# Padding rows ahead of each expert's region, late tiles laid out from the end, first tile taken from two units

## The chip, the cores and the metric

One core of one Trainium2 chip runs the whole kernel. The metric is the device time of one execution in microseconds (us). Times inside the profile are counted from the first instruction of one profiled execution, its span.

## What is computed

There are 1024 tokens of 128 features, in four batches of 256. A first layer mixes three small two-layer networks for each batch (one of them chosen by a label), weighted by a softmax gate that is taken from the batch's first token. A second layer is a mixture of eight experts: each token goes to its two best experts, weighted by a softmax over the two logits, and an expert is `(silu(x W1) * (x W3)) W2`, with `x` multiplied by the weight first.

```python
    # first layer, per batch
    eo = relu(x @ wi[label]) @ wo[label]; s0, s1 = two shared networks of the same form
    w = softmax(relu(concat(eo[:, 0], s0[:, 0], s1[:, 0]) @ g1) @ g2)
    y = eo * w[0] + s0 * w[1] + s1 * w[2]
    # second layer
    logits = y @ Wg + bg
    topv, topi = top_k(logits, 2); w = softmax(topv)
    for e in range(8):
        xs = y[..., None, :] * w[..., None]
        h = silu(xs @ W1[e]) * (xs @ W3[e])
        out += where(topi == e, h @ W2[e], 0).sum(over the two choices)
    return x + out
```

## The kernel before

**The first stage** goes over four units (u = 0 to 3), one batch each. TensorE multiplies a unit up (`up`, three matmuls for one product, because values are split into a high and a low part), down in two halves of 128 tokens (`down(u, q, h)`, network q, half h), and takes the gate from the first tokens (`gate_hidden`, `gate_logits`). VectorE (DVE) answers with `gate_input`, `gate_spread`, `gate_max`, `gate_weights`, and `combine(u)` makes `yT`, the unit's output. `route(u)` on TensorE gives the logits and the tokens back; `choose(u)` on VectorE takes the two best experts; `ranks(u)` on TensorE counts each pair's place among the pairs of its expert; `slots(u)` on VectorE turns that into a row number. Then `scatter(u)` on GpSimd (POOL) issues four indirect DMAs, which write a unit's 512 pairs (row, pair number, weight) into `slot_rows` in HBM, where each expert has a region of its own.

**The second stage** goes over tiles of 128 rows. A tile's rows belong to one expert; it is loaded by SyncE (`load_tile`), transposed on TensorE (`transpose_x`), split into high and low part by ScalarE (`slot_x_hi`) and VectorE (`slot_x_lo`), multiplied up (`slot_up`, U1 for W1 and U3 for W3, three matmuls each), passed through Silu on ScalarE (`silu`) and multiplied on VectorE (`gated_hidden`, whose result is called hid here), transposed (`transpose_h`), multiplied down (`slot_down`), copied (`copy_y`) and scattered to `pair_out` by GpSimd (`store_pairs`). `step(j)` on each engine does what the engine has to do while tile j is under way: on TensorE it transposes a later tile, finishes tile j-1 and j-2 and multiplies tile j+1 up. Tiles 0 to 3 are the head (written out), the others run in a loop, and this execution has 20 tiles.

**The join of the two stages** is what the change is about. Which expert a tile belongs to and where its rows start stand in a table (`tile_exp`, `tile_row`), which VectorE works out on one partition. The first five tiles (EARLY) are full tiles known from the first three units: `early_full`, `early_experts`, `early_rows` (L715 to L734) run in unit 3 before `gate(3)`, and SyncE loads those tiles when unit 2's scatter has landed. TensorE transposes tiles 0 and 1 before `route(3)` (L1133 to L1135), with twenty filling matmuls ahead of them (L1132). The late tiles (5 to 19) need the totals over all units: `early_used`, `late_count`, `late_past`, `late_experts`, `late_rows` (L736 to L807) are spread between the head's steps on VectorE. Each expert's rows fill its region from the front, so its last tile is partly empty; `pad_slots` (L243) writes 128 padding rows behind each expert's last row, when the totals are known, with eight DMAs (six on SyncE, two on ScalarE), and the late tiles are loaded after these have landed. The weights of a pair come from Exp on ScalarE (`pair_exp_of`) and three steps on VectorE (`pair_weights`); behind the last of them ScalarE changes its table to Silu (L568).

Every engine takes its instructions in the written order; the engines meet by semaphores, such as `s_tab` (steps of the table), `s_rows_out` (scatters that have landed), `s_sxc` (low part of a tile ready), `s_mul` (hid ready). On one engine, `link` makes the next instruction wait for the one before it.

## Time and profile before

| what | value |
|---|---|
| device time, median of 3 runs | 134.11 us (132.25 to 134.4) |
| device time of the profiled execution | 132.68 us |
| its span | 130.8 us |
| mean granted TensorE clock | 0.961 |
| busy in the span: TensorE, VectorE, ScalarE, GpSimd | 86%, 46%, 50%, 43% |

The rows further below are in us from the span's start. The first number is the start, the second the length; in brackets stands how long the engine was idle before, and who ended that. Matmul ends are modelled, so distances are best taken from start to start.

### The profile page before, as it was taken

Reading aid. Unit: us, or ns where it says so; the run is one execution under the profiler, and the core shown is the slowest. Engines: PE = TensorE matmul, PEld = TensorE weight load, DVE = VectorE, ACT = ScalarE, POOL = GpSimd, SP = SyncE. Lnnn points to the kernel's source line nnn. Section 1 sums busy time; section 2 is a strip of 40 time slices with the busy share of each in tenths; the row PEclk is TensorE's granted clock in tenths of the full one; section 3 lists DMA queues with packets and bytes.
Section 4 is the critical chain, followed back from the end, with each engine's and each line's share of the span. In section 5 each row is a group of like instructions: output and inputs, shape, how many; then the busy total and the mean of one; then the engine's idle time right before and its main releaser. Section 6 shows DMA issues by size and latency. Waiting matters only on the chain.

```text
span 130.8 us, 2992 instructions
## 1 busy us (share of the span) xinstructions
PE 112.1 (86%) x854; PEld 101.6 (78%) x855; DVE 60.3 (46%) x221; ACT 65.7 (50%) x139; POOL 55.9 (43%) x71
## 2 busy tenths in 40 slices
PE   6898999999999899888985999999999999991000
PEld 6798999999999799766873998888999888890000
DVE  0500367525755634676980555333345543440063
ACT  3584578867845840177532654564556445530000
POOL 6230740389178758905833333332443333446000
PEclk9999999999999999999999999999999999999555
DMA  4999999999302001222422222111112000001373
GB/s 88 311 283 334 368 363 379 382 316 298 106 21 66 1 21 57 62 55 70 116 81 65 67 63 60 27 29 23 41 39 56 32 20 25 20 23 45 93 279 122
DMA packets 18434, 16.04 MB, mean 123 GB/s; under 512 B 2272, under 2 KB 14565, under 8 KB 18418
## 3 DMA queue, kind: packets, MB, share of 16 engines
q1 hardware_dynamic: 16976, 13.57, 34.1%
q0 software_dynamic: 1152, 2.13, 5.1%
q8 instruction: 9, 0.15, 0.4%
q10 hardware_dynamic: 290, 0.14, 0.4%
q14 instruction: 7, 0.06, 0.2%
HBM read 12.57 MB, written 3.52 MB: 123 GB/s over the span
## 4 chain that ended last, share of the span: by engine, by line
PE 61%; DMA 13%; DVE 10%; issue 5%; ACT 4%; POOL 3%; SPq 2%; POOLq 0%
PE cond_out L951 12%; PE bank L1072 6%; PE small L1081 5%; PE bank L1081 5%; PE cond_out L895 5%; PE cond_out L893 5%; PE cond_out L894 5%; PE bank L893 4%; DMA wi_raw<-slot_rows 3%; DMA wi_raw<-pair_out 3%; PE bank L894 3%; PE bank L895 3%; DMA wi_raw<-in_L_cond_swi 3%; POOL slot_rows L406 2%; DMA slot_rows<-rows,slot_u 2%
## 5 line engine op out<-in xcount | busy, mean ns | idle before, releaser
L441 POOL DMA_INDIRECT pair_out<-y_sb,pair_no x20 | 19.7, 983 | 35.2 <-DVE y_sb L825 32.8
L951 PE MATMUL cond_out<-h_sb,wo_sb 128*128 128x128 f32 x192 | 24.6, 279 | 0.3 <-ACT h_sb L481 0.3
L406 POOL DMA_INDIRECT slot_rows<-rows,slot_u x16 | 16.2, 1011 | 19.5 <-DVE slot_u L698 15.9
L951 PEld LDWEIGHTS cond_out<-h_sb,wo_sb 128*128 128x128 f32 x192 | 22.7, 192 | 0.7 <-issue 0.5
L549 ACT ACTIVATE h_sb<-cond_out,wi_raw 128x512 f32<-128x512 f32 x20 | 13.7, 686 | 18.1 <-PE cond_out L895 18.1
L893 PE MATMUL cond_out<-w_hi,slot_xlo 128*128 x40 | 17.5, 437 | 0.0
L811 DVE TENSOR_TENSOR slot_xlo<-tokens_ps,slot_xhi 128x128 fp32r<-128x128 f32 x18 | 5.2, 289 | 24.3 <-ACT slot_xhi L545 24.3
L481 ACT ACTIVATE h_sb<-bank 128x512 f32<-128x512 f32 x22 | 13.0, 598 | 6.0 <-PE bank L895 5.3
L895 PE MATMUL cond_out<-w_hi,slot_xhi 128*128 x40 | 15.8, 396 | 0.0
L894 PE MATMUL cond_out<-w_lo,slot_xhi 128*128 x40 | 15.7, 391 | 0.0
L817 DVE SCALAR_TENSOR_TENSOR h_sb<-cond_out,wi_raw,h_sb 128x512 f32<-128x512 f32 x20 | 14.8, 740 | 0.0
L553 ACT ACTIVATE h_sb<-bank 128x512 f32<-128x512 f32 x20 | 11.9, 597 | 5.1 <-PE bank L1072 5.0
L893 PE MATMUL bank<-xT_hi,wi_lo 128*128 128x256 f32 x44 | 13.5, 308 | 0.8 <-DVE wi_lo L615 0.7
L1072 PE MATMUL bank<-wg_ident,h_sb 128*128 128x128 f32 x80 | 12.2, 274 | 0.4 <-issue 0.4
L894 PE MATMUL bank<-xT_lo,wi_hi 128*128 128x256 f32 x44 | 12.4, 282 | 0.0
L895 PE MATMUL bank<-xT_hi,wi_hi 128*128 128x256 f32 x44 | 12.4, 282 | 0.0
L1072 PEld LDWEIGHTS bank<-wg_ident,h_sb 128*128 128x128 f32 x80 | 9.2, 141 | 2.3 <-DVE h_sb L817 0.8
L1081 PE MATMUL small<-w_sb,h_sb 128*128 x80 | 10.7, 276 | 0.0
L1081 PE MATMUL bank<-w_sb,h_sb 128*128 x80 | 10.6, 275 | 0.0
L1081 PEld LDWEIGHTS small<-w_sb,h_sb 128*128 128x128 f32 x80 | 9.7, 192 | 0.1
L1081 PEld LDWEIGHTS bank<-w_sb,h_sb 128*128 128x128 f32 x80 | 9.7, 192 | 0.0
L415 POOL TENSOR_TENSOR w_lo<-w_raw,w_hi 128x1024 fp32r<-128x1024 f32 x4 | 9.5, 2368 | 0.1
(129 smaller groups left out, 180.0 us busy)
## 6 DMA issues: line engine op xcount, KB each, us to landing
w_raw<-in_L_ffn_W SPq DMA_DIRECT2D x16, 256.0 KB, 4.9
w_sb<-in_L_ffn_W SPq DMA_DIRECT2D x8, 256.0 KB, 5.8
wi_raw<-slot_rows SPq DMA_DIRECT2D x20, 66.0 KB, 1.9
wi_raw<-in_L_cond_wi SPq DMA_DIRECT2D x4, 256.0 KB, 4.5
wo_sb<-in_L_cond_wo SPq DMA_DIRECT2D x4, 256.0 KB, 5.7
wi_raw<-pair_out SPq DMA_DIRECT2D x4, 256.0 KB, 3.9
wi_raw<-in_L_cond_swi SPq DMA_DIRECT2D x2, 256.0 KB, 3.5
wo_sb<-in_L_cond_swo SPq DMA_DIRECT2D x2, 256.0 KB, 4.2
```

The source lines that it names most:

```text
L406: pool.indirect_dma_start(slot_rows[:, :], bass.IndirectOffsetOnAxis(slot_u[:, r:r + 1], 0), rows[:, r, :], None).then_inc(s_rows_out[u == ...
L441: pool.indirect_dma_start(pair_out[:, :], bass.IndirectOffsetOnAxis(pair_no[:, j % STEPS:j % STEPS + 1], 0), y_sb[:, j % OUTS, :], None, b ...
L481: A(h_sb[:, q, p * KP * S:(p + 1) * KP * S], hidden_bank(g)[:, :], ACT.Relu).then_inc(s_relu, 1)
L549: A(act1[:, p, :], u1_ps[p], ACT.Silu, scale=slot_x[:, i, D + 1:D + 2]).then_inc(s_silu, 1)
L553: A(hidT[:, p, :], hT_ps[:, :], ACT.Copy).then_inc(s_hTc, 1)
L817: V.scalar_tensor_tensor(hid[:, p, :], u3_ps[p], slot_x[:, i, D + 1:D + 2], act1[:, p, :], ALU.mult, ALU.mult).then_inc(s_mul, 1)
L893: mm(o, lhs[1], rhs[0], start=start, stop=False)
L894: mm(o, lhs[0], rhs[1], start=False, stop=False)
L895: return mm(o, lhs[0], rhs[0], start=False, stop=stop)
L951: ins = mm(o, wo_sb[:, wi_of(u, q), k, :], h_sb[:, q, k * S + h * P:k * S + (h + 1) * P], start=(k == 0), stop=(k == KC - 1))
L1072: ins = tr(hT_ps[:, k * P:(k + 1) * P], hid[:, p, k * P:(k + 1) * P], ident[:, :])
L1081: ins = mm(y_ps[p][:, 0:D], hidT[:, p, k * P:(k + 1) * P], w, start=(k == 0), stop=(k == KC - 1))
```

## The change

The 128 padding rows stand now in front of each expert's rows, at a place that is known in advance: two DMAs (eight regions, and 256 rows at the end) write them behind the weight loads, and the eight late ones are gone. Late tiles are laid out backwards from an expert's last row, so that the first late tile of an expert reaches into its padding, or into rows that an early tile has already done (those are done twice, with the same result). One full tile (FIRST) is taken from the totals over units 0 and 1 (`first_full`, `first_past`, `first_table`), and four (NEXT) from three units. Tile 0's load waits for the scatters of units 0 and 1 alone. On TensorE the second half of `down(3)`, which stood ahead of the tiles, goes behind the first halves and the transposition of tile 0, U1 of tile 0 stands ahead of `route(3)` and U3 behind it, tile 1's transposition follows, and ten filling matmuls are left of twenty. VectorE combines unit 3 in two halves. The last unit's weights come from Silu of the difference of the two logits, divided by it: two steps on GpSimd (`last_gap`), one on ScalarE, a reciprocal on VectorE, two more on GpSimd (`last_pair_weights`); the Silu table is loaded behind the last gate's Exp. `w13_lo` of expert 7 goes from GpSimd to VectorE.

```diff
-    SLOT_ROWS = E * REGION + P
+    SLOT_ROWS = E * REGION + 2 * P
+    FIRST = 1
+    NEXT = EARLY - FIRST
...
-        def pad_slots(eng, experts):
...
+            sp.wait_ge(s_pad, 2)
...
+            sp.dma_start(in_front, pad[:, :].unsqueeze(1).to_broadcast([P, E, ROW])).then_inc(s_fill, 16)
+            sp.dma_start(at_end, pad[:, :].unsqueeze(1).to_broadcast([P, 2, ROW])).then_inc(s_fill, 16)
...
             sp.wait_ge(s_tab, 2)
-            first_rows = [row_of(j) for j in range(EARLY - 1)]
-            sp.wait_ge(s_rows_out[0], 16 * TOPK * TPB * (NU - 1))
-            for j in range(EARLY):
-                load_tile(0, j, first_rows[j] if j < len(first_rows) else None)
-            pad_slots(sp, range(SP_PADS))
+            r = row_of(0)
+            sp.wait_ge(s_rows_out[0], 16 * TOPK * TPB * (NU - 2))
+            load_tile(0, 0, r)
+            sp.wait_ge(s_tab, 4)
+            next_rows = [row_of(j) for j in range(FIRST, EARLY)]
+            sp.wait_ge(s_rows_out[1], 16 * TOPK * TPB)
+            for j in range(FIRST, EARLY):
+                load_tile(0, j, next_rows[j - FIRST])
+            sp.wait_ge(s_fill, 32)
             sp.wait_ge(s_tab, 5)
             late_row = row_of(EARLY)
-            used = count_used(sp)
-            sp.wait_ge(s_fill, 16 * (E + 1))
-            sp.wait_ge(s_rows_out[1], 16 * TOPK * TPB)
+            sp.wait_ge(s_rows_out[2], 16 * TOPK * TPB)
             for j in range(EARLY, STEPS):
                 load_tile(0, j, late_row if j == EARLY else None)
+            used = count_used(sp)
...
+            def last_gap():
+                pool.wait_ge(s_top, TPB * NU)
+                link(pool.tensor_tensor(gap[:, :], top_v[:, :, 1], top_v[:, :, 0], ALU.subtract))
+                pool.tensor_scalar(gap[:, :], gap[:, :], -1e-12, None, ALU.min).then_inc(s_gap, 1)
+            def last_pair_weights():
+                w = weight_of_pair[:, NT - TPB:, :]
+                pool.wait_ge(s_rex, TPB * NU)
+                pool.wait_ge(s_grec, 1)
+                link(pool.tensor_tensor(w[:, :, 1], exp2[:, :], denom[:, :], ALU.mult))
+                link(pool.tensor_scalar(w[:, :, 0], w[:, :, 1], -1.0, 1.0, ALU.mult, ALU.add))
...
             slot_x_hi(0, 0)
+            gate_exp_of(NU - 1)
+            A(silu_first[:, :], f32(xT_hi[:, 0:1]), ACT.Silu)
+            silu(0, 0, 0)
             slot_x_hi(1, 1)
             rows_of(NU - 1)
-            pair_exp_of(NU - 1)
-            A(gate_sum[:, :], gate_sum[:, :], ACT.Silu)
+            last_pair_silu()
+            slot_x_hi(2, 0)
...
-            combine(NU - 1)
+            gate_input(NU - 1)
+            early_used()
+            gate_spread(NU - 1)
             slot_x_lo(0, 0)
+            gate_max(NU - 1)
+            gate_weights(NU - 1)
+            combine_half(NU - 1, 0)
+            combine_half(NU - 1, 1)
+            choose(NU - 1)
             slot_x_lo(1, 1)
-            choose(NU - 1)
             count_choices(NU - 1)
-            pair_weights(NU - 1)
+            gap_reciprocal()
             slots(NU - 1)
-            padding_rows()
+            late_totals()
             step(0, 0)
-            early_used()
             late_count()
+            late_start()
+            late_past()
             step(0, 1)
-            late_past()
+            late_rows()
             late_experts()
             step(0, 2)
-            late_rows()
...
-            warm(20)
-            transpose_x(0, 0, 0)
+            down(NU - 1, 0, 1, 0, 2)
+            gate_hidden(NU - 1)
+            down(NU - 1, 0, 1, 2, KC)
+            gate_logits(NU - 1)
+            down(NU - 1, 1, 1)
...
+            down(NU - 1, CHOSEN, 1)
...
+            slot_up(0, 0, expert[0], U1)
+            route(NU - 1)
+            slot_up(0, 0, expert[0], U3)
             transpose_x(1, 0, 1)
-            route(NU - 1)
...
-            slot_up(0, 0, expert[0])
+            warm(10, u1_ps[1])
             ranks(NU - 1)
```

TensorE around the last routing, before: from the gate's logits of unit 3 (L972) over the table's first read (L1056), the filling matmuls (L907), the transpositions of tiles 0 and 1 (L1053) and the routing (L981) to tile 0's multiplication (L893).

```order
L972 MATMUL small<-g_sb,gate_hid 128x3 [waits slots_ready,gate_hidden_spread]
L951 MATMUL cond_out<-h_sb,wo_sb 128x128 x4
L1056 TENSOR_LOAD tile_exp [waits tile_table_ready]
L1056 ISA x2
L907 MATMUL bank<-ones_bf 128x128 x20
L1053 MATMUL bank<-wg_ident,wi_raw 128x128 [waits tile_loaded0]
L1053 MATMUL bank<-wg_ident,wi_raw 128x128 [waits tile_loaded1]
L981 MATMUL tokens_ps<-wg_ident,yT 128x136 [waits rows_copied,yT_ready]
L981 MATMUL tokens_ps<-wg_ident,yT 128x136
L893 ISA [waits w2_loaded,slot_x_lo_ready,w13_lo_ready_gpsimd,w13_lo_ready_vector]
L893 MATMUL cond_out<-w_hi,slot_xlo 128x512
L894 REGISTER_ALU
```

The same place now, from the gate's logits (L1072) to the routing (L1081); L993 to L995 in it are U1 of tile 0.

```order
L1072 MATMUL small<-g_sb,gate_hid 128x3 [waits slots_ready,gate_hidden_spread]
L1051 MATMUL cond_out<-h_sb,wo_sb 128x128 x4
L1161 TENSOR_LOAD tile_exp [waits tile_table_ready]
L1161 ISA x2
L1051 MATMUL cond_out<-h_sb,wo_sb 128x128 x4
L993 ISA [waits w2_loaded,slot_x_lo_ready,w13_lo_ready_gpsimd,w13_lo_ready_vector]
L993 MATMUL cond_out<-w_hi,slot_xlo 128x512
L994 REGISTER_ALU
L994 MATMUL cond_out<-w_lo,slot_xhi 128x512
L995 MATMUL cond_out<-w_hi,slot_xhi 128x512
L1081 MATMUL tokens_ps<-wg_ident,yT 128x136 [waits rows_copied,yT_ready]
L1081 MATMUL tokens_ps<-wg_ident,yT 128x136
```

Two groups of down matmuls and U1 stand now between the gate's logits and the routing, and neither the filling matmuls nor a wait for tile 1.

VectorE around the last routing, before: from the combination of unit 3 (`yT`) over the low parts of tiles 0 and 1 (L811) and the choice of experts to the first two steps of the weights (L685, L686).

```order
L650 TENSOR_SCALAR yT<-cond_out,gate_w 128x256 [waits routing_product_done,cond_down_done,dve_step]
L652 SCALAR_TENSOR_TENSOR yT<-cond_out,gate_w,yT 128x256 [waits dve_step] x2
L811 TENSOR_TENSOR slot_xlo<-bank,slot_xhi 128x128 [waits slot_x_hi_ready] x2
L662 TENSOR_TENSOR logits<-tokens_ps,bg_sb 128x16 [waits route_exp_ready,routing_product_done]
L666 MAX top_v<-logits 128x8 [waits logits_ready]
L666 MAX top_v<-logits 128x8
L669 MAX_INDEX top_i<-top_v,logits 128x8 [waits top_values_ready]
L669 MAX_INDEX top_i<-top_v,logits 128x8
L674 TENSOR_TENSOR chosen<-small,top_i 128x32 [waits dve_step]
L679 TENSOR_REDUCE prior<-chosen 128x8 [waits chosen_ready]
L685 TENSOR_SCALAR denom<-exp 128x2 [waits route_exp_ready]
L686 RECIPROCAL rows<-denom 128x2 [waits dve_step]
```

The same place now.

```order
L682 TENSOR_SCALAR yT<-cond_out,gate_w 128x128 [waits routing_product_done,dve_step]
L684 SCALAR_TENSOR_TENSOR yT<-cond_out,gate_w,yT 128x128 [waits dve_step] x2
L682 TENSOR_SCALAR yT<-cond_out,gate_w 128x128 [waits cond_down_done,dve_step]
L684 SCALAR_TENSOR_TENSOR yT<-cond_out,gate_w,yT 128x128 [waits dve_step] x2
L714 TENSOR_TENSOR logits<-tokens_ps,bg_sb 128x16 [waits route_exp_ready,routing_product_done]
L718 MAX top_v<-logits 128x8 [waits logits_ready]
L718 MAX top_v<-logits 128x8
L721 MAX_INDEX top_i<-top_v,logits 128x8 [waits top_values_ready]
L721 MAX_INDEX top_i<-top_v,logits 128x8
L726 TENSOR_TENSOR chosen<-small,top_i 128x32 [waits dve_step]
L905 TENSOR_TENSOR slot_xlo<-bank,slot_xhi 128x128 [waits slot_x_hi_ready]
L731 TENSOR_REDUCE prior<-chosen 128x8 [waits chosen_ready]
```

The combination has six steps in place of three, tile 0's low part is gone from here (it stands ahead of the gate's maximum), and tile 1's stands behind the choice.

VectorE in the head, before: from hid of tile 0 (L817) over tile 2's low part and five steps of the table to hid of tile 1 and tile 3's low part.

```order
L817 SCALAR_TENSOR_TENSOR h_sb<-cond_out,wi_raw,h_sb 128x512 [waits slot_up_done]
L811 TENSOR_TENSOR slot_xlo<-tokens_ps,slot_xhi 128x128 [waits slot_x_hi_ready]
L738 TENSOR_SCALAR tl_ahead<-tl_cum 1x8
L739 TENSOR_TENSOR tl_used<-tl_ahead 1x8 [waits dve_step]
L741 SCALAR_TENSOR_TENSOR tl_late<-tl_ahead,tile_start 1x18
L786 TENSOR_TENSOR tl_cmp<-bank,full_tiles 1x64 [waits dve_step]
L788 TENSOR_REDUCE tl_all<-tl_cmp 1x8 [waits dve_step]
L815 COPY pair_no<-wi_raw 128x1 [waits silu_ready,dve_step]
L817 SCALAR_TENSOR_TENSOR h_sb<-cond_out,wi_raw,h_sb 128x512 [waits slot_up_done]
L811 TENSOR_TENSOR slot_xlo<-tokens_ps,slot_xhi 128x128 [waits slot_x_hi_ready]
```

The same place now, from hid of tile 0 to hid of tile 1.

```order
L911 SCALAR_TENSOR_TENSOR h_sb<-cond_out,wi_raw,h_sb 128x512 [waits slot_up_done]
L905 TENSOR_TENSOR slot_xlo<-tokens_ps,slot_xhi 128x128 [waits slot_x_hi_ready]
L875 TENSOR_TENSOR tl_cmp<-tl_tot,full_tiles 1x64
L877 TENSOR_REDUCE tl_all<-tl_cmp 1x8 [waits dve_step]
L880 TENSOR_TENSOR tl_left<-tl_all,tl_used 1x8 [waits dve_step]
L881 SCALAR_TENSOR_TENSOR tl_start<-tl_left,tl_tot 1x8 [waits dve_step]
L887 SCALAR_TENSOR_TENSOR tl_skip<-tl_start,tl_tot 1x8 [waits dve_step]
L754 TENSOR_TENSOR tl_pre<-upto,tl_left 1x64
L755 TENSOR_REDUCE tl_cum<-tl_pre 1x8 [waits dve_step]
L759 TENSOR_TENSOR tl_past<-tl_cum,tile_no 1x144 [waits dve_step]
L909 COPY pair_no<-wi_raw 128x1 [waits silu_ready,dve_step]
L911 SCALAR_TENSOR_TENSOR h_sb<-cond_out,wi_raw,h_sb 128x512 [waits slot_up_done]
```

Eight steps of the table stand between the two in place of five; fewer are left for the places behind tile 1.

## Rows read from the trace of the kernel before

**Rows 1.** Page, part 2: the granted clock of TensorE in 40 equal slices, in tenths.

```profile
PEclk9999999999999999999999999999999999999555
```

**Rows 2.** The chain that ended last, in order of time: start, us, what.

```profile
50.68 2.39 DMA slot_rows<-rows,slot_u
...
58.01 1.28 ACT L568
...
68.56 2.49 DMA wi_raw<-slot_rows
```

**Rows 3.** Timeline of TensorE from 45 to 85 us.

```profile
48.17 2.94 PE L951 MATMUL cond_out<-h_sb,wo_sb 128*128 128x128 f32 x24
50.96 0.73 PE L965 MATMUL tokens_ps<-gate_in,g_sb 128*128 128x1 f32 x6
...
52.52 0.28 PE L972 MATMUL small<-g_sb,gate_hid 128*128 128x3 f32 x2
...
55.89 0.33 PE L1053 MATMUL bank<-wg_ident,wi_raw 128*128 128x128 f32 x1 [0.35 <-DMA wi_raw<-slot_rows]
56.05 0.64 PE L981 MATMUL tokens_ps<-wg_ident,yT 128*128 128x136 f32 x4
56.49 0.49 PE L893 MATMUL cond_out<-w_hi,slot_xlo 128*128 x1
...
57.28 0.40 PE L893 MATMUL cond_out<-w_hi,slot_xlo 128*128 x1
...
63.17 0.27 PE L1053 MATMUL tokens_ps<-wg_ident,wi_raw 128*128 128x128 f32 x1
...
66.56 0.63 PE L1072 MATMUL bank<-wg_ident,h_sb 128*128 128x128 f32 x4 [0.41 <-issue]
...
71.09 0.33 PE L1053 MATMUL tokens_ps<-wg_ident,wi_raw 128*128 128x128 f32 x1 [1.61 <-DMA wi_raw<-slot_rows]
```

**Rows 4.** Timeline of VectorE (DVE) from 45 to 85 us.

```profile
48.28 0.21 DVE L717 SCALAR_TENSOR_TENSOR tl_cmp<-small,full_tiles 1x64 f32<-1x64 f32 x1 [2.01 <-PE small L1003]
...
50.30 0.14 DVE L627 COPY gate_in<-cond_out 128x3 f32<-128x3 f32 x1
51.72 0.29 DVE L631 TENSOR_SCALAR gate_hid<-tokens_ps 128x128 f32<-128x128 f32 x1 [1.28 <-PE tokens_ps L965]
...
53.90 0.48 DVE L650 TENSOR_SCALAR yT<-cond_out,gate_w 128x256 f32<-128x256 f32 x1
54.42 1.00 DVE L652 SCALAR_TENSOR_TENSOR yT<-cond_out,gate_w,yT 128x256 f32<-128x256 f32 x2
...
56.77 0.17 DVE L662 TENSOR_TENSOR logits<-tokens_ps,bg_sb 128x16 f32<-128x16 f32 x1
...
57.88 0.38 DVE L679 TENSOR_REDUCE prior<-chosen 128x8 bf16<-128x128 bf16 x1
...
59.02 0.19 DVE L698 TENSOR_REDUCE slot_u<-picked 128x4 uint32<-128x32 f32 x1
...
60.19 0.74 DVE L817 SCALAR_TENSOR_TENSOR h_sb<-cond_out,wi_raw,h_sb 128x512 f32<-128x512 f32 x1
60.84 0.28 DVE L811 TENSOR_TENSOR slot_xlo<-tokens_ps,slot_xhi 128x128 fp32r<-128x128 f32 x1
```

**Rows 5.** Timeline of GpSimd (POOL) from 26 to 85 us.

```profile
36.09 1.36 POOL L406 DMA_INDIRECT slot_rows<-rows,slot_u  x1 [2.78 <-DVE slot_u L698]
...
63.85 0.97 POOL L406 DMA_INDIRECT slot_rows<-rows,slot_u  x1 [0.30 <-issue]
64.85 0.74 POOL L411 TENSOR_TENSOR x_tok<-rows,x_tok 128x256 f32<-128x256 f32 x1
```

**Rows 6.** Timeline of ScalarE, from 45 to 85 us, and of VectorE, from 26 to 45 us.

```profile
56.26 0.28 ACT L545 ACTIVATE slot_xhi<-bank 128x128 fp32r<-128x128 f32 x1 [0.40 <-PE bank L1053]
56.97 0.66 ACT L491 ACTIVATE rows<-tokens_ps 128x256 f32<-128x256 f32 x2 [0.44 <-DVE logits L662]
...
35.37 2.35 DVE L619 TENSOR_TENSOR w_lo<-w_raw,w_hi 128x1024 fp32r<-128x1024 f32 x2
```

More of the change, by code:

```diff
@@ L936, in up, with down @@
                 ins.then_inc(s_up, 1)
-            def down(u, q, h):
+            def down(u, q, h, first=0, last=KC):
                 if h == 0:
@@ L1038, in _ @@
                 up(u, CHOSEN, 1)
-                down(u, 0, 0)
                 if u == NU - 1:
```

221 lines of the change are left out of this document (151 added, 70 removed).

## Prediction

> **What bounds the kernel now.** I read four views in this order: the granted clock on the page, the chain that ended last, and then the timelines of TensorE, VectorE, GpSimd and ScalarE over the join of the two stages. The reader should first see that the clock is full from the first slice to the 37th and falls only when TensorE has run out of work [rows 1]; so the clock takes nothing before the end. The chain then shows that TensorE carries both stages, and that it leaves TensorE between 50 and 71 us: over unit 2's scatter and its landing, the table load of ScalarE, and the load of tile 5, issued at 68.56 and 2.49 long [rows 2]. TensorE shows the two places where this costs time. `route(3)` starts at 56.05, behind the transposition of tile 1 at 55.89, which waited for a load, though `yT` was ready at 54.42 + 1.00 = 55.42 [rows 3, 4]. And tile 5's transposition at 71.09 has 1.61 us of idle time ahead of it, ended by a load [rows 3]. From there the tile loop runs without such waits, so whatever brings that transposition forward brings the end forward by as much. I therefore follow one moment: **the transposition of tile 5, now at 71.09.**
>
> **The gate and the routing.** Ahead of `gate_hidden(3)` stand now three groups of down products and half of a fourth, where four stood. Three groups take 50.96 - 48.17 = 2.79, one 0.93 [rows 3], so half a group, 0.47, goes; the transposition of tile 0 comes in, at most 0.33 by its length [rows 3], and I take 0.2. `gate_hidden` starts at 50.96 - 0.47 + 0.2 = 50.7. VectorE has to be ready by then: its early table took ten steps in 50.30 - 48.28 = 2.02, 0.2 each [rows 4], and three steps and `w13_lo` of expert 7 come in front. That is 1.17 (half of the 2.35 for two) [rows 6], but it lies before the totals, which move ahead by a group of products (0.93); the thirteen steps end at about 50.0, and `gate_input` still waits for the down products. So this edit costs nothing as long as the first halves end later than 50.0.
>
> The gate's logits started 52.52 - 50.96 = 1.56 behind `gate_hidden`, because a group of products lay between. Now it is the spread that sets them: 51.72 - 50.96 = 0.76, and 0.29 long [rows 3, 4], so 50.7 + 1.1 = 51.8. The combination follows 53.90 - 52.52 = 1.38 later [rows 3, 4], at 53.2. It was three steps of 0.52 and becomes six of half the size. Pure size would give 0.26 each, no gain from size 0.52; a step of 128x128 is 0.28 long and waits 0.04 for its link [rows 4], and I take 0.34, near that row. Six make 2.0 (1.6 to 3.1), so `yT` ends at 55.2. The second halves of the products, which are the cover for this order, end at 51.8 + 0.1 + 2 x 0.93 = 53.8, before the fourth step needs them; U1 of tile 0 (57.28 - 56.49 = 0.79 [rows 3]) fits behind them, to 54.6. `route(3)` starts at 55.25, **0.8 earlier**: 0.6 of it because tile 1 no longer stands ahead, the rest from the gate.
>
> **From the routing to hid of tile 1.** The logits follow 0.72 behind the routing, at 56.0, and the choice is done 1.1 later [rows 3, 4]. But tile 1's transposition comes behind the routing (0.44) and U3 (0.79), at 56.5, its high part 0.37 later and 0.28 long [rows 3, 6], and on ScalarE `rows_of(3)` is queued behind it: 57.1 + 0.66 = 57.8, where it ended at 57.63 before [rows 6]. Nothing is gained there, except that the table load of 1.28 [rows 2] no longer follows. On VectorE come tile 1's low part to 57.45, the count (0.38 [rows 4]), a reciprocal and the two steps of `slots`, about 0.2 each: slots at 58.4 instead of 59.02 + 0.19 = 59.21. One copy of the totals, and hid of tile 0 starts at 58.65 instead of 60.19 [rows 4], its Silu done long before.
>
> Behind it, tile 2's low part and eight table steps stand ahead of hid of tile 1. The low part ends 0.93 behind hid's start (60.84 + 0.28 - 60.19 [rows 4]), the eight steps take 8 x 0.2 and 0.15 more for the one of 144 elements, 1.75: hid of tile 1 at 61.4, tile 3's low part at 62.3, and TensorE's step 2 at 62.35 instead of 63.17 [rows 3]. VectorE is what TensorE waits for here. Step 2 took 66.56 - 63.17 = 3.39 with 0.41 of idle time, and step 3 ended at 71.09 - 1.61 = 69.48, 2.92 later [rows 3]. With these TensorE is ready for tile 5 at 68.65, without the 0.41 at 68.25.
>
> **Tile 5.** Its load needs the last scatter. The four steps on GpSimd are not in the trace in this size; the nearest row is 128x256 at 0.74 [rows 5], so each lies between nothing and 0.74 plus a link. I take 0.3, link included, since the size is 128x2. The first two start behind the best values, at 56.5, and end ahead of `rows_of(3)`, which hides them; Silu of the difference ends at 57.8 + 0.25, and the last two make it 58.7. From the end of the slots to the start of the fourth indirect DMA it took 63.85 - 59.21 = 4.64 [rows 4, 5], so 63.3; landing 2.39 later at 65.7, and a tile load of 2.49 with 0.2 of issue [rows 2] gives 68.4. The eight padding writes are gone from this path; the two that replace them stand behind the weight loads, some 20 us before tile 5's load waits for them, and that distance hides them. If it did not, tile 5 would wait, and nothing else.
>
> Here a rule of the Trainium skill speaks against the change. The trace has an indirect DMA of 1.36 where its neighbours take 0.97, and it started at 36.09, inside the 2.35 of two VectorE subtractions with both inputs in SBUF [rows 5, 6]. The Trainium skill, "SBUF — State Buffer" (SBUF: two separate sides), says that VectorE and GpSimd share a pair of ports as an exclusive lock, and that such an instruction of the one blocks the other for its whole length. With the 0.4 of the row added to each, the four steps would put tile 5 at about 69.3, and the saving would be 1.8.
>
> **The sum.** Tile 5 is there at 68.4, TensorE at 68.25 to 68.65: I take 68.45, so 71.09 - 68.45 = 2.65 us are saved. The loop, its 20 tiles and the end stay as they are; the last tile of an expert is now full, which may cost its scatter 0.1. The profiled execution took 132.68, 1.88 more than its span: 132.68 - 2.65 = 130.0. The median of the runs, 134.11, lies 1.43 above that execution; from it the same saving gives 131.5. I forecast the middle, **130.7**. With six steps of 0.26, no idle time in step 3 and GpSimd steps at nothing, the saving would be 3.6; with steps of 0.52 and dearer GpSimd steps 1.5. The forecast's own range is 129.3 to 131.9.
>
> **The rivals.** *GpSimd becomes the bound.* If each of its four steps costs as much as the row of 0.74 with a link, 1.0, then Silu can start at 58.5 and ends at 58.75, the last two steps at 60.75, and tile 5 comes 4.64 + 2.39 + 2.7 later, at 70.5: 0.6 saved, 132.1 from its own time. For it: the steps now stand in a row over three engines, with four handovers; against it: their size.
>
> *VectorE becomes the bound of the head.* Eight table steps at 0.35 instead of 0.2, or a late copy of the totals, put hid of tile 1 1.2 later, and all steps with it: 1.4 saved, 131.3. For it: VectorE is in front of TensorE at 62.3 already; against: ten such steps took 0.2 each.
>
> *The first tile does not come early.* If tile 0's load stood behind the padding writes, U1 would move behind the routing: 0.8 lost on TensorE, 1.9 saved, 130.8. Against it: unit 1's scatter began at 36.09 [rows 5], and tile 0 is needed at about 50.
>
> *The clock falls, and the kernel gets slower.* Ten of twenty filling matmuls are gone, and TensorE waits between U1 and the routing (about 0.7) and around it. If the granted clock fell to 1.2 GHz there, the products of the 13 us from 55 to 68 would take up to twice as long: up to 143. It turns slower by over 2% when more than 5.3 us of them (2.65 saved and 2.7) run at the low level. Against it: 1.61 us of idle time ahead of tile 5 left the clock at 2.4 GHz [rows 1, 3], and no wait of the sum is as long. The Trainium skill, "TensorE: Matmul & The Clock Gate" (HAM oscillation — how this bites in real kernels), says that a loop whose waits are long enough falls back to half clock in every round; the rows show waits of this kernel that are not.
>
> **How the numbers follow.** Forecast 0.72, GpSimd 0.09, VectorE 0.08, first tile late 0.03, clock 0.08. Two per cent, about what a measurement of this kernel can tell from no change, are 2.7 us, almost the saving itself: of the 0.72 I give 0.40 to more than that, and 0.32 to less. With the middle three cases, 0.52 lie within 2%, and 0.08 are slower. The range leaves out the clock and the ends of the unknown costs: 129.0 to 133.2.
>
> **What would show it.** In the profile after, the routing of unit 3 starts near 55.25, hid of tile 0 near 58.65, TensorE's step 2 near 62.3, tile 5's transposition near 68.4 with almost no idle time ahead, and the loop keeps its pace. The four GpSimd steps show their length at last. It is wrong if `gate_hidden(3)` waits for VectorE past 51, if the last scatter starts no earlier than before, if tile 5's transposition still waits over 1 us for its load, or if the granted clock dips between 54 and 68 us.

## The result, and the profile after

| kernel | median us | runs |
|---|---|---|
| before | 133.75 (132.25 to 134.9) | 20 |
| changed | 131.26 (130.57 to 132.2) | 20 |

The ratio is 0.9844, with a 95% interval of 0.9819 to 0.9869: 2.1 us (1.8 to 2.4) faster, under 2%. The ratio leaves out four slow runs of the kernel before, over 1.5% above its fastest, so it shows less than the 2.5 us between the two medians. The profiled execution took 131.49, its span 129.7. The forecast was 130.7, and 0.52 for "within 2%".

The granted clock of TensorE, part 2 of the profile's page [rows 1 before]: it is full until TensorE runs out of work, so the one rival in which the kernel gets slower didn't come.

```profile
PEclk9999999999999999999999999999999999999655
```

The timeline of TensorE, with the places of [rows 3]. L1103 are the totals, L1065 `gate_hidden`, L1081 `route(2)` and `route(3)`, L1158 the transposition of a tile (here tiles 2, 4 and 5):

```profile
35.43 2.84 PE L1051 MATMUL cond_out<-h_sb,wo_sb 128*128 128x128 f32 x24
38.20 0.17 PE L1103 MATMUL small<-prior,ones_bf 128*1 128x8 bf16 x1
...
39.29 0.73 PE L1065 MATMUL tokens_ps<-gate_in,g_sb 128*128 128x1 f32 x6
...
43.82 0.73 PE L1081 MATMUL tokens_ps<-wg_ident,yT 128*128 128x136 f32 x4 [0.25 <-DVE yT L700]
...
51.48 0.75 PE L1065 MATMUL tokens_ps<-gate_in,g_sb 128*128 128x1 f32 x6
...
56.48 0.73 PE L1081 MATMUL tokens_ps<-wg_ident,yT 128*128 128x136 f32 x4 [0.81 <-DVE yT L684]
...
60.02 0.27 PE L1158 MATMUL tokens_ps<-wg_ident,wi_raw 128*128 128x128 f32 x1
...
63.66 0.33 PE L1158 MATMUL tokens_ps<-wg_ident,wi_raw 128*128 128x128 f32 x1 [0.52 <-DVE slot_xlo L905]
...
66.64 0.63 PE L1177 MATMUL bank<-wg_ident,h_sb 128*128 128x128 f32 x4
...
69.40 0.27 PE L1158 MATMUL tokens_ps<-wg_ident,wi_raw 128*128 128x128 f32 x1
```

Three things are to be seen. Tile 5's transposition at 69.40 has no idle time ahead, where 1.61 stood. `route(3)` waits 0.81 for `yT`, no longer for a tile. And unit 2 has something new: the totals of two units stand between the third and the fourth group of its down products, so that four groups take 39.29 - 35.43 = 3.86.

The timeline of VectorE [rows 4 before]: the six half steps of the combination, the slots, hid of tile 0, tile 2's low part, hid of tile 1.

```profile
54.14 0.35 DVE L682 TENSOR_SCALAR yT<-cond_out,gate_w 128x128 f32<-128x128 f32 x1
54.53 0.74 DVE L684 SCALAR_TENSOR_TENSOR yT<-cond_out,gate_w,yT 128x128 f32<-128x128 f32 x2
55.30 0.35 DVE L682 TENSOR_SCALAR yT<-cond_out,gate_w 128x128 f32<-128x128 f32 x1
55.69 0.74 DVE L684 SCALAR_TENSOR_TENSOR yT<-cond_out,gate_w,yT 128x128 f32<-128x128 f32 x2
...
59.18 0.19 DVE L750 TENSOR_REDUCE slot_u<-picked 128x4 uint32<-128x32 f32 x1
...
59.55 0.74 DVE L911 SCALAR_TENSOR_TENSOR h_sb<-cond_out,wi_raw,h_sb 128x512 f32<-128x512 f32 x1
60.64 0.29 DVE L905 TENSOR_TENSOR slot_xlo<-tokens_ps,slot_xhi 128x128 fp32r<-128x128 f32 x1 [0.35 <-ACT slot_xhi L573]
...
62.67 0.74 DVE L911 SCALAR_TENSOR_TENSOR h_sb<-cond_out,wi_raw,h_sb 128x512 f32<-128x512 f32 x1
```

The combination takes 55.69 + 0.74 - 54.14 = 2.29 where three whole steps took 1.52 [rows 4]. Behind hid of tile 0, VectorE waits 0.35 for tile 2, whose transposition (60.02) stands behind U1 of tile 1.

The timeline of GpSimd [rows 5 before]: the four new steps show their length, and the last scatter its first and fourth indirect DMA.

```profile
57.77 0.19 POOL L410 TENSOR_TENSOR gap<-top_v 128x2 f32<-128x2 f32 x1 [3.00 <-DVE top_v L718]
58.06 0.23 POOL L411 TENSOR_SCALAR gap<-gap 128x2 f32<-128x2 f32 x1
59.19 0.20 POOL L417 TENSOR_TENSOR rows<-exp,denom 128x2 f32<-128x2 f32 x1 [0.90 <-DVE denom L707]
59.47 0.20 POOL L418 TENSOR_SCALAR rows<-rows 128x2 f32<-128x2 f32 x1
60.19 1.07 POOL L428 DMA_INDIRECT slot_rows<-rows,slot_u  x1 [0.52 <-POOL rows L418]
...
64.10 0.96 POOL L428 DMA_INDIRECT slot_rows<-rows,slot_u  x1 [0.30 <-issue]
```

The chain that ended last, at its end: the last scatter, a piece that waited for nothing in the profile, and the first load of the pairs.

```profile
117.83 2.35 DMA pair_out<-y_sb,pair_no
120.25 0.44 issue
120.69 3.56 DMA wi_raw<-pair_out
```

**Distances between fixed places.** The first product of the profile after started at 6.22, of the profile before at 5.66, and in the repeat of the changed kernel (a0 below) at 5.20: that belongs to an execution. So the table takes distances from start to start, all read from the timelines: `gate_hidden` of unit 1 to that of unit 3, from there to `route(3)`, to tile 5's transposition, to the DMA of the last scatter, and to the issue of the first load of the pairs. All names but before and after are experiments, told below.

| profile | gate 1 to gate 3 | gate 3 to route(3) | route(3) to tile 5 | tile 5 to last scatter | last scatter to pairs |
|---|---|---|---|---|---|
| before | 24.28 | 5.09 | 15.04 | 48.41 | 2.34 |
| b0 (before again) | 24.28 | 5.60 | 15.08 | 48.30 | 2.34 |
| pad | 24.27 | 6.27 | 13.70 | 48.29 | 2.87 |
| pad2 | 24.29 | 4.87 | 13.62 | 48.41 | 2.87 |
| after | 24.22 | 5.00 | 12.92 | 48.43 | 2.86 |
| a0 (after again) | 24.21 | 5.00 | 12.85 | 48.40 | 2.86 |
| expw | 24.22 | 5.01 | 14.36 | 48.41 | 2.93 |
| tot | 24.11 | 5.01 | 12.83 | 48.41 | 2.86 |
| t2 | 24.21 | 5.01 | 12.48 | 48.32 | 2.85 |
| both | 24.11 | 5.00 | 12.42 | 48.38 | 2.87 |
| whole | 24.21 | 5.16 | 12.92 | 48.43 | 2.86 |
| pooldelay | 24.20 | 5.01 | 12.99 | 48.54 | 2.87 |
| nowarm | 24.21 | 5.00 | 13.56 | 48.30 | 2.87 |

In kernels that do the same in a stretch, most columns repeat to about 0.1 from execution to execution (the tile loop, 48.29 to 48.54, to 0.25), where the ratios below have intervals of about 1 us. From `gate_hidden(1)` to tile 5 it took 44.41 in the profile before and 42.14 and 42.06 in the two after: 2.3 saved. The end gives 0.52 back.

### The profile page after: what moved, and what is told of

Its sections match the earlier page's. It is cut to its first block, busy times and chain, and to the rows that moved or that the text cites. A ratio compares the mean times of both kernels' runs of the same rounds, so it can differ in the third digit from the quotient of the medians.

```text
span 129.7 us, 2944 instructions
## 1 busy us (share of the span) xinstructions
PE 112.0 (86%) x845; PEld 101.3 (78%) x846; DVE 62.0 (48%) x231; ACT 65.6 (51%) x138; POOL 54.9 (42%) x77
## 4 chain that ended last, share of the span: by engine, by line
PE 74%; DVE 9%; DMA 8%; issue 4%; ACT 2%; POOL 1%; SPq 0%; POOLq 0%; DVEq 0%
PE cond_out L1051 15%; PE cond_out L993 7%; PE cond_out L995 6%; PE cond_out L994 6%; PE bank L1177 6%; PE small L1186 6%; PE bank L1186 6%; PE bank L993 5%; PE bank L994 4%; PE bank L995 4%; DMA wi_raw<-in_L_cond_swi 3%; DMA wi_raw<-pair_out 3%; PE tokens_ps L1081 2%; DMA pair_out<-y_sb,pair_no 2%; PE tokens_ps L1158 2%
## 5 line engine op out<-in xcount | busy, mean ns | idle before, releaser
L428 POOL DMA_INDIRECT slot_rows<-rows,slot_u x16 | 16.7, 1043 | 16.2 <-DVE slot_u L750 12.0
L993 PE MATMUL cond_out<-w_hi,slot_xlo 128*128 x40 | 17.7, 442 | 0.0
L995 PE MATMUL cond_out<-w_hi,slot_xhi 128*128 x40 | 15.8, 396 | 0.0
L993 PE MATMUL bank<-xT_hi,wi_lo 128*128 128x256 f32 x44 | 13.5, 307 | 1.3 <-DVE wi_lo L645 1.1
L995 PE MATMUL bank<-xT_hi,wi_hi 128*128 128x256 f32 x44 | 12.4, 282 | 0.0
L993 PEld LDWEIGHTS bank<-xT_hi,wi_lo 128*128 128x128 f32 x44 | 8.3, 190 | 1.9 <-issue 1.4
```

The lines of the kernel that those rows point to most:

```text
L428: pool.indirect_dma_start(slot_rows[:, :], bass.IndirectOffsetOnAxis(slot_u[:, r:r + 1], 0), rows[:, r, :], None).then_inc(s_rows_out[max( ...
L993: mm(o, lhs[1], rhs[0], start=start, stop=False)
L995: return mm(o, lhs[0], rhs[0], start=False, stop=stop)
```

## The experiments

Each was timed in five rounds beside the kernel before on the same chip (b0 and halfend are single executions); the median and the ratio to it stand with the interval. The theory after the result: the time between the routing and tile 5 was won as predicted (the wait for the padding, the table load), the gate and the routing gave less, and two costs stand outside the prediction, the totals in unit 2 and the end. Rivals: the gain comes from one part alone, or another wait sets the pace now.

**a0**, the changed kernel again, with no edit.

> The changed kernel itself, once more, beside the variants and the kernel before. Theory: what the first profile pair shows in the join (tile 5's transposition 2.55 us earlier, once the later start of the first stage is taken off) is the change; the 0.57 us by which the first product was late in that profile belongs to that execution, and will be another number here (5.6 to 6.3 us for the first product). Rival: the change itself delays the start, then the first product is again at about 6.2. The 0.29 us around the totals of two units (down products of unit 2) and the longer end (last scatter landing to SyncE's first load 0.44 instead of 0.17) should be there again if they belong to the change. Time: 2.0 to 2.5 us under the kernel before.

131.02, ratio 0.9872 (0.9816 to 0.9928). Its distances agree with those of the profile after to 0.07, and with its first product at 5.20 the rival, a start that the change delays, is out.

**pad and pad2**, the padding part alone, put into the kernel before: everything else (five tiles from three units, Exp and table load, order of TensorE) as before. With it go the new steps of the late table, and SyncE reads the number of used tiles behind tile 5's load. Cut to its core:

```diff
-                pad_slots(act, range(SP_PADS + j, E)[:1])
-            pad_slots(sp, range(SP_PADS))
...
-            sp.wait_ge(s_fill, 16 * (E + 1))
+            sp.wait_ge(s_fill, 32)
...
+            sp.dma_start(in_front, pad[:, :].unsqueeze(1).to_broadcast([P, E, ROW])).then_inc(s_fill, 16)
+            sp.dma_start(at_end, pad[:, :].unsqueeze(1).to_broadcast([P, 2, ROW])).then_inc(s_fill, 16)
```

> The kernel before with the padding part alone: padding rows in front, late tiles laid out from the end, five early tiles as before, first tile after three units, Exp and the old weights. Theory (both parts count): the 1.61 us of waiting ahead of tile 5 goes almost whole, since the late table is ready behind hid of tile 1 and no padding write stands between the scatter and the load; the join up to step 1 of the head stays as it was. 1.3 to 1.8 us under the kernel before. Rival (the padding writes hid behind the scatter anyway, tile 5 waited for the scatter): under 0.5 us, and tile 5's transposition still waits over 1 us. Second rival (the padding part is everything): as fast as the changed kernel, 2.0 to 2.5 under the kernel before.

132.81, ratio 0.9962 (0.9926 to 0.9997): 0.5 faster, and the expected 1.3 to 1.8 were missed. Tiles 0 and 1 and tile 5 in TensorE's timeline of this profile:

```profile
56.47 0.56 PE L1047 MATMUL bank<-wg_ident,wi_raw 128*128 128x128 f32 x2 [1.91 <-DMA wi_raw<-slot_rows]
...
70.56 0.27 PE L1047 MATMUL tokens_ps<-wg_ident,wi_raw 128*128 128x128 f32 x1
```

Tile 5's wait is gone, but the first tiles waited 1.91 where they waited 0.30 and then 0.35 [rows 3]. Whether that belongs to the part, or to the one execution, the repeat was to tell.

> The padding part alone, once more. In its one profile the load of the first tile took 3.58 where it took 2.05 in the kernel before, and the first tile's transposition waited 1.91 for it. If that belongs to the part (five loads at once behind a scatter, in other places than before), it comes again: 3.3 or more, and the time is 0.3 to 0.7 below the kernel before. If it belonged to that one execution, the load takes 2.0 to 2.5, the first tile's transposition stands at 55.3 to 55.6, tile 5's at about 69.5, and the execution is about 1.2 shorter than the earlier one; the median then still says how often which happens.

132.38, ratio 0.9973 (0.993 to 1.0016). The same two places:

```profile
54.88 0.77 PE L1047 MATMUL bank<-wg_ident,wi_raw 128*128 128x128 f32 x2 [0.31 <-DMA wi_raw<-slot_rows]
...
69.10 0.27 PE L1047 MATMUL tokens_ps<-wg_ident,wi_raw 128*128 128x128 f32 x1
```

It belonged to the execution, as the kernel is the same: from the issue of the first tile's load (52.84 and 52.87) to its transposition it took 3.63 in the one profile and 2.01 in the other. The part itself saves 1.34 to 1.46 between routing and tile 5 in both (third distance), as its theory had it, and loses 0.53 at the end: some 0.9, which lies at the edge of both intervals. The medians show 0.4 to 0.5. Whether the first load is long more often with the part than without it isn't known from two profiles of each.

**b0**, a second profile of the kernel before.

> The kernel before, a second profile of it, for three numbers that so far stand on one: the load of the first tile (2.05), the wait ahead of tile 5 (1.61), and the end (the last scatter's DMA 2.15, then 0.17 until the first load of the pairs). Theory: the wait ahead of tile 5 is 1.4 to 1.8 again, and the end is 2.3 to 2.4 long from that DMA's start to the load, against 2.8 in all kernels with the padding in front. Rival: the end varies by itself, and shows 2.8 here too; then nothing was lost at the end.

Tiles 0 and 1, tile 5, and from the chain the end:

```profile
56.07 0.54 PE L1053 MATMUL bank<-wg_ident,wi_raw 128*128 128x128 f32 x2 [1.27 <-DMA wi_raw<-slot_rows]
...
71.52 0.33 PE L1053 MATMUL tokens_ps<-wg_ident,wi_raw 128*128 128x128 f32 x1 [1.53 <-DMA wi_raw<-slot_rows]
```

```profile
119.82 2.15 DMA pair_out<-y_sb,pair_no
122.16 0.33 SPq L350
```

The wait ahead of tile 5 is there again, and the end is 2.34 again. The first tile's load took 2.96 from its issue (53.11) to the transposition, where it took 55.21 - 53.23 = 1.98 in the profile before. So in the four profiles in which tile 0 waits for the third scatter, `route(3)` stands 4.87, 5.09, 5.60 and 6.27 behind `gate_hidden(3)`; in all those in which it doesn't, and whose combination is halved, 5.00 or 5.01. The early first tile takes a load of varying length off the path. With the new order around it, it gains 0.09 here against the profile before, and over the four on average 5.46 - 5.00 = 0.46; a kernel with the early tile alone was not run.

**t2**, the transposition of tile 2 ahead of U1 of tile 1.

```diff
-            slot_up(1, 1, expert[1], U1)
             pe.wait_ge(s_row, 2 * NU)
             transpose_x(2, 0)
+            slot_up(1, 1, expert[1], U1)
```

> The changed kernel with the transposition of tile 2 ahead of U1 of tile 1 instead of behind it. Theory: in the changed kernel VectorE waits 0.35 us for tile 2's high part, because its transposition stands behind the totals and U1 (three products, 0.8 us), and all that follows in the head stands behind that wait: hid of tile 1, tile 3's low part, step 2. So step 2 comes 0.35 to 0.45 earlier, and the time falls by as much if tile 5's load (issued at 66.5 in the first profile) is there in time, else by less. Rival: VectorE's table steps take the gap up, or tile 5 is late: no change beyond 0.1.

130.17, ratio 0.9792 (0.9744 to 0.984). Tile 2's low part now stands right behind hid of tile 0, in VectorE's timeline:

```profile
58.70 0.74 DVE L911 SCALAR_TENSOR_TENSOR h_sb<-cond_out,wi_raw,h_sb 128x512 f32<-128x512 f32 x1
59.36 0.28 DVE L905 TENSOR_TENSOR slot_xlo<-tokens_ps,slot_xhi 128x128 fp32r<-128x128 f32 x1
```

Tile 5 stands 12.48 behind `route(3)` instead of 12.85 (a0): the wait of 0.35 was on the path, through VectorE.

**tot**, the totals of two units behind the gate's product instead of ahead of the last group.

```diff
-                if u == NU - 2:
-                    pe.wait_ge(s_slot, u)
-                    totals(u)
                 down(u, 0, 1)
                 gate_hidden(u)
+                if u == NU - 2:
+                    pe.wait_ge(s_slot, u)
+                    totals(u)
...
-                    first_full()
                     gate_input(u)
+                    first_full()
```

> The changed kernel with the totals over two units taken behind the gate's first product of unit 2 instead of between two groups of down products (VectorE reads them behind gate_input). Theory: one small product between groups of down products costs TensorE about 0.29 us (3.86 instead of 3.57 for the four groups), because the stream of products breaks twice; beside the gate's small products it costs 0.1. Then route(2) comes 0.2 us earlier and the time falls by 0.2. Rival: the 0.29 is VectorE's (gate_input behind the first step of the first tile's table), or is lost again at the gate's maximum: no change.

130.6, ratio 0.9818 (0.9771 to 0.9864), not separable from a0. The four groups of unit 2 take 3.57 in its timeline (35.16 to 38.73), without the 0.29, but the totals and their first step now lie between `gate_hidden(2)` and `route(2)`, which stands 4.71 behind it instead of 4.52. So 0.10 is left of the expected 0.2, as the first distance says.

**both**, t2 and tot together.

> The changed kernel with two more moves: the transposition of tile 2 ahead of U1 of tile 1, and the totals of two units behind the gate's product. Apart they gave 130.17 and 130.6 against 131.02. Theory: they lie at two places, one after the other, and add up: in the trace 0.10 between the down products of unit 2 and route(2) (8.28 instead of 8.38), and 0.3 at tile 2's low part, so tile 5's transposition stands 0.4 earlier against route(2) and the first product than in the changed kernel; time 130.0 (129.6 to 130.4). Rival: tile 5's load becomes the wait, since TensorE is ready for it sooner and the load is not; then there is idle time of 0.1 or more ahead of tile 5's transposition, and the time is that of the one move, 130.2 to 130.6.

130.76, ratio 0.9816 (0.9769 to 0.9863). In the distances they add up: 24.11 and 12.42, without idle time ahead of tile 5 (67.84 from the span's start, against 68.45 in a0). The medians don't show it: both edits together are some 0.5, less than these intervals can tell. The theory holds in the trace, and no version is shown by its time to beat the changed kernel.

**whole**, unit 3 combined in three whole steps.

```diff
-            combine_half(NU - 1, 0)
-            combine_half(NU - 1, 1)
+            combine(NU - 1)
```

> The changed kernel with unit 3 combined in three steps of 128x256 instead of six halves. Theory: the halves give back almost nothing, because six took 2.28 where three take 1.52, and the whole combination can begin when the second halves of the products are done, about 54.9; it ends at 56.4, as the six do: route(3) within 0.15 of before, time 131.0 (130.7 to 131.4). Rival, the prediction's own reading (six steps of 0.34 end at 55.2, a whole one only at 56.4): 0.4 or more is lost and route(3) stands 0.4 later against gate_hidden(3); time 131.4 to 131.8.

131.55, ratio 0.9886 (0.9833 to 0.9939): by the median above what the theory expected, but not separable from a0. VectorE's timeline:

```profile
54.37 0.49 DVE L698 TENSOR_SCALAR yT<-cond_out,gate_w 128x256 f32<-128x256 f32 x1 [0.95 <-PE cond_out L1050]
```

It waits 0.95 for the second halves of the products and then runs as before. `route(3)` is 0.16 later: the halves begin earlier, and their shorter steps give nearly all of it back. The theory expected at most 0.15, the prediction's reading 0.4 or more.

**pooldelay**, four more GpSimd steps of the same size ahead of the last scatter.

```diff
                 link(pool.tensor_scalar(w[:, :, 0], w[:, :, 1], -1.0, 1.0, ALU.mult, ALU.add))
+                for _ in range(4):
+                    link(pool.tensor_scalar(w[:, :, 0], w[:, :, 1], -1.0, 1.0, ALU.mult, ALU.add))
```

> The changed kernel with four more linked GpSimd steps of 128x2 (the second weight, formed again with the same value) ahead of unit 3's scatter: 4 x 0.28 = 1.1 us more on the path over the last scatter to tile 5's load. Theory: TensorE and VectorE set tile 5 now and the load is there 0.4 to 0.8 before it is wanted, so tile 5's transposition moves 0.3 to 0.7 and shows as much idle time, ended by the load; time 131.3 to 131.8 against 131.0. Rival one: GpSimd's path is the bound already; then all of 1.1 is lost, 132.1. Rival two: the path has much slack; then nothing is lost and there is no idle time.

130.88, ratio 0.988 (0.9836 to 0.9924). The steps in GpSimd's timeline, the issue of tile 5's load in SyncE's, and tile 5 in TensorE's:

```profile
58.71 1.03 POOL L420 TENSOR_SCALAR rows<-rows 128x2 f32<-128x2 f32 x4
60.27 1.07 POOL L430 DMA_INDIRECT slot_rows<-rows,slot_u  x1 [0.53 <-POOL rows L420]
```

```profile
66.62 3.53 SPq L312 DMA_DIRECT2D wi_raw<-slot_rows  x3
```

```profile
68.44 0.33 PE L1160 MATMUL tokens_ps<-wg_ident,wi_raw 128*128 128x128 f32 x1
```

The scatter starts 60.27 - 55.45 = 4.82 behind `route(3)` instead of 60.19 - 56.48 = 3.71, 1.11 later, and tile 5 only 0.07 to 0.14, without idle time ahead; here it uses its load 68.44 - 66.62 = 1.82 behind the issue (SyncE's row holds three loads; this is the first). So in the changed kernel the load is there 1.0 or more before it is wanted, more than the 0.4 to 0.8 of the theory; its rival without any loss is the nearer one.

**nowarm**, without the ten filling matmuls that were left.

```diff
-            warm(10, u1_ps[1])
```

> The changed kernel without the ten filling matmuls that were left (0.65 us of TensorE behind tile 1's transposition, 56.8 to 57.45). Theory: they fill a wait for the choice of experts and cost nothing, and the granted clock doesn't need them: the ranks start at the same distance from route(3) (2.0), the clock stays full until the last slices, time 131.0 (130.6 to 131.4). Rival one, clock: with 0.65 more of idle time the granted clock falls in some slice between 54 and 68 us, and the time goes up by 1 or more. Rival two: they hold the ranks back, and the time falls by 0.2 or more.

130.86, ratio 0.985 (0.9805 to 0.9895). Three stretches of its profile by engine: columns are the stretch, its length, busy time (and instructions) of TensorE, its weight loads, VectorE, ScalarE and GpSimd, the granted clock, the DMA share and GB/s.

```profile
56.00:58.00 2.00, 1.62 (x15) 1.07 (x13) 1.42 (x10) 0.76 (x4) 0.42 (x2) 1.00 0.20 44
58.00:60.00 2.00, 1.73 (x6) 1.30 (x7) 1.41 (x7) 0.16 (x2) 1.01 (x3) 0.64 0.00 0
60.00:62.00 2.00, 2.00 (x8) 1.57 (x8) 1.37 (x8) 1.13 (x3) 1.42 (x2) 0.50 0.16 46
```

The first two of them in a0, whose clock is full in all three:

```profile
56.00:58.00 2.00, 2.00 (x24) 1.63 (x23) 1.50 (x11) 0.83 (x4) 0.42 (x2) 1.00 0.21 45
58.00:60.00 2.00, 1.84 (x10) 1.19 (x8) 1.60 (x9) 0.66 (x3) 1.08 (x3) 1.00 0.00 0
```

The clock rival has its case after all: between 58 and 60 the granted clock falls to half, 1.2 GHz, and is full again from 62; `route(3)` to tile 5 takes 13.56 instead of 12.85, 0.71 more. None of the nine profiles of the changed kernel and its variants that keep the ten filling matmuls shows such a dip. So they seem to carry the clock here, but this is one profile, and what lets the clock fall is not shown. The length of a single wait doesn't tell the cases apart: ahead of this fall TensorE waited 0.82 at most, and in expw, the next experiment, it waited 1.51 with the clock full:

```profile
61.73 0.33 PE L1154 MATMUL tokens_ps<-wg_ident,wi_raw 128*128 128x128 f32 x1 [1.51 <-DVE slot_xlo L901]
```

The median shows no loss. The mean clock of the profiled execution, 0.951, is the lowest of the six; the others lie at 0.957 to 0.969, those of a0 at 0.957 to 0.968. So it isn't known in how many executions the clock falls.

**expw**, the last unit's weights as before, all else as in the changed kernel.

```diff
-            last_gap()
             scatter(3)
...
-            A(silu_first[:, :], f32(xT_hi[:, 0:1]), ACT.Silu)
-            silu(0, 0, 0)
             slot_x_hi(1, 1)
             rows_of(NU - 1)
-            last_pair_silu()
+            pair_exp_of(NU - 1)
+            A(silu_first[:, :], f32(xT_hi[:, 0:1]), ACT.Silu)
+            silu(0, 0, 0)
...
-            gap_reciprocal()
+            pair_weights(NU - 1)
             slots(NU - 1)
```

> The changed kernel with the last unit's weights as in the kernel before: two Exp on ScalarE behind the rows, the table load of Silu behind them, Silu of tile 0 behind that, and four steps on VectorE ahead of the slots in place of the reciprocal; the GpSimd steps and the early table load are gone. Theory: this is the largest piece of the gain between the routing and tile 5: hid of tile 0 waits for its Silu again, 1.3 to 1.6 later against route(3) (3.07 in the changed kernel, 4.4 to 4.7 here), the scatter starts 0.8 to 1.0 later, tile 5's transposition 1.1 to 1.5; time 132.2 to 132.7. Rival: the wait behind that, of tile 2's low part and the table, takes it up, and tile 5 stands less than 0.6 later; time 131.0 to 131.6.

132.46, ratio 1.0005 (0.9966 to 1.0044): as slow as the kernel before, and some 1.5 slower than pooldelay and nowarm on the same chip. ScalarE's timeline, and hid of tile 0 in VectorE's:

```profile
57.98 0.49 ACT L514 ACTIVATE exp<-top_v 128x1 f32<-128x1 f32 x2
58.49 1.28 ACT L593 ACT_TABLE_LOAD   x1
59.78 0.20 ACT L593 ACTIVATE silu_first<-xT_hi 128x1 f32<-128x1 f32 x1
```

```profile
60.73 0.74 DVE L907 SCALAR_TENSOR_TENSOR h_sb<-cond_out,wi_raw,h_sb 128x512 f32<-128x512 f32 x1
```

Hid of tile 0 stands 60.73 - 55.72 = 5.01 behind `route(3)`, instead of 3.07, and tile 5 at 14.36 instead of 12.92 and 12.85. In the new order the Silu weights are worth about 1.5, the largest piece. And the parts don't add: the padding part alone has tile 5 at 13.66, with the new order but without the Silu weights it stands at 14.36. The rows point to the cause: Exp starts 57.98 - 55.72 = 2.26 behind `route(3)`, where in pad2 it starts 1.46 behind, because ScalarE first takes the high part of tile 1, whose transposition now stands behind U3; the table load and Silu of tile 0 follow Exp. What the Silu weights are worth in the old order was not run.

The table load takes 1.28 here, and the next step follows at once. The Trainium skill, "ScalarE: Activation LUTs" (What ACT_TABLE_LOAD costs), has 1283 ns for it, which agrees, and some 1380 ns of drain besides; between Exp's end (58.47) and the load (58.49), and the load's end (59.77) and the next step (59.78), no drain is to be seen, and the measurement counts.

**halfend**, for the end. Cut to its core:

```diff
-                                        y_sb[:, j % OUTS, :], None, bounds_check=TOPK * T - 1,
+                                        y_sb[:, j % OUTS, :], None, bounds_check=TOPK * T - 1 if j < ALWAYS else TOPK * T // 2 - 1,
```

> For the end alone: the changed kernel with the last three tiles' scatters bounded to pair numbers below half, so that each writes only about half of its rows (the stores of the other rows are left out; that half of the pairs is filled with zeros about 20 us in, which no time is read from). Theory: the end became longer by 0.53 (2.87 instead of 2.34 from the start of the last scatter's DMA to the first load of the pairs) because the last tile now writes 128 rows where it wrote 51 rows and 77 dropped ones; with half the rows the DMA is 2.1 to 2.25 long and the distance 2.3 to 2.45. Rival: it comes from the order of SyncE's instructions (the number of used tiles is read later); then it stays at 2.8 to 2.9.

The end of the chain:

```profile
119.15 2.19 DMA pair_out<-y_sb,pair_no
121.42 0.45 issue
121.86 0.33 SPq L356
```

The DMA is 2.19 long instead of 2.35, and 2.15 in the kernel before, so most of the 0.2 by which it grew come from the rows that the last tile writes now. The distance is 2.71, which neither theory nor rival expected, and a third of the loss is explained: the piece of 0.45 stays, so that 0.52 lie between the DMA's end and the load, where the kernel before has 0.19 in both profiles. SyncE's code there is the same before and after the change. All kernels with the padding in front also read the number of used tiles later, and that was not tested apart. Where these 0.33 come from is open.

## Why the prediction held, and where it did not

The saving up to tile 5 was put at 2.65, and is 2.27 and 2.35 by distances. The end was put at 0.1, and takes 0.52. Together 1.8 against the profile before, whose first tile landed early for its kind, and 2.3 to 2.4 against b0; the runs say 2.1. The forecast started halfway between own time and median, at 133.4, and 131.26 / 0.9844 is 133.3: the start was right, and the saving about 0.55 too large, inside the stated range. The lower end of the forecast's own range doesn't follow from its sum: a saving of 3.6 from that middle gives 129.8, not 129.3.

- **The step that failed is "`route(3)` starts at 55.25, 0.8 earlier".** From `gate_hidden(1)` to `route(3)` the profile before takes 29.37, the one after 29.22: 0.15. `gate_hidden(3)` itself was right: from `route(2)`, 7.66 instead of 8.00, 0.34 where 0.26 was forecast. But the totals over two units, a new product in unit 2 that the prediction didn't count, cost 0.29 there. And from `gate_hidden(3)` it is 5.00, put at 4.55: the combination begins 54.14 - 51.48 = 2.66 behind it, put at 2.5, and the six half steps, put at 0.34 and 2.0 in all, are 0.39 apart and take 2.29. So the gate with its combination, put at a gain of 0.2, gave none: `yT` is ready 55.69 + 0.74 - 43.82 = 12.61 behind `route(2)`, where it was 54.42 + 1.00 - 42.96 = 12.46 before, 0.15 later. Against that profile the sum closes: 0.6 for tile 1, less 0.15, less 0.29, is 0.16. The routing of unit 2 in the profile before:

```profile
42.96 0.73 PE L981 MATMUL tokens_ps<-wg_ident,yT 128*128 128x136 f32 x4 [0.25 <-DVE yT L652]
```

- **"0.6 of it because tile 1 no longer stands ahead"** is right for the execution that it was read from, and for no other. What is removed is a wait that varied by 1.4 over four profiles.
- **From the routing to tile 5** the prediction had 13.20, and it is 12.92 and 12.85. Hid of tile 0 was put 3.40 behind `route(3)`, and is 3.07; tile 2's low part was put to end 0.93 behind hid's start, and ends 1.38 behind it, because its transposition stands behind U1 of tile 1 (t2). Step 2 stands at 7.18 (put 7.10). The idle time of 0.41 in step 3, of which half was counted, is gone: 66.64 - 63.66 = 2.98.
- **Tile 5.** The wait for the padding went, as put; the scatter has landed and tile 5's load is issued 66.54 - 64.10 = 2.44 behind the fourth indirect DMA's start, put at 2.39. But the load takes 1.82 at most (pooldelay), not 2.49 and 0.2, so TensorE and VectorE set the place, with 1.0 or more to spare; the forecast had both at the same time. The issue in SyncE's timeline:

```profile
66.54 3.53 SPq L312 DMA_DIRECT2D wi_raw<-slot_rows  x3
```

- **GpSimd.** Four steps of 0.19 to 0.23, 0.28 apart with their link (put 0.3): the rival is refuted (pooldelay). No step of VectorE beside them is a subtraction like that of the prediction's other sum, and the 0.4 that it added to each was not paid. A longer row stands where VectorE now has `w13_lo` of expert 7, which subtracts two operands in SBUF: the first indirect DMA of unit 2 took 1.42, its neighbours 0.97, and began with 0.56 of that subtraction still to run; in the profile before, without the subtraction, it took 0.98. There the trace agrees with the Trainium skill, "SBUF — State Buffer" (SBUF: two separate sides), by which a VectorE instruction with two inputs in SBUF holds ports that GpSimd needs until it ends.

The row of that DMA in GpSimd's timeline, and of the subtraction in VectorE's:

```profile
47.71 1.42 POOL L428 DMA_INDIRECT slot_rows<-rows,slot_u  x1 [2.20 <-DVE slot_u L750]
```

```profile
47.05 1.22 DVE L649 TENSOR_TENSOR w_lo<-w_raw,w_hi 128x1024 fp32r<-128x1024 f32 x1
```

- **VectorE as the bound of the head**: tile 2's low part ends at 60.93 and hid of tile 1 starts at 62.67, so the eight table steps took 1.74, put at 1.75; hid of tile 1 stands 62.67 - 56.48 = 6.19 behind `route(3)`, put at 6.15 and by the rival 1.2 later. VectorE is what step 2 waits for (0.52), as put.
- **The first tile** came early (its transposition stands at 50.93, without a wait). **The clock** stayed full, and nowarm shows how near it was: with the other ten matmuls gone it fell in one profile, at 0.71 and not at the several us of the rival. The reason given against the rival, no wait as long as 1.61, was not enough: that profile had none above 0.82.
- **That the two padding writes cost nothing** held; **that the end stays as it is** didn't.

## What to carry to other kernels

Measure stages from start to start between fixed places in the profile: here most repeat to 0.1 us, and settled, in one profile each, edits of 0.1 to 0.4 that five rounds of timing couldn't. A wait that ends with a DMA is a spread and not a number; read it from several executions before pricing its removal. And parts of a change need not add: a new order can cost time until another part takes the wait out of it.

## What was not expected of the hardware

- The load of the first tile, issued behind the third scatter, took 1.98, 2.01, 2.96 and 3.63 to its use in four executions.
- In the one profile without the ten small filling matmuls the granted clock fell to 1.2 GHz (0.64 and 0.50 in two stretches of 2 us), though TensorE had waited 0.82 at most; in the nine with them it stayed at 2.4 GHz, in expw over a wait of 1.51.
- An elementwise step of half the columns (128x128 for 128x256) takes 0.35 to 0.37 instead of 0.48 to 0.50: halving it costs half as much again in all.
- Between the landing of the last scatter and SyncE's next DMA, behind the same code, lie 0.19 in both profiles of the kernel before, and 0.50 to 0.52 in all twelve with the padding in front.
